# A transformer block on one core: the seam between its cross-attention and its latent attention is rearranged

## The edit

1. In the last group of stage 1 the weighted sums and output products of the four tiles go to eight different PSUM banks, and TensorE issues the weighted sum of tile t+1 ahead of the output product of tile t. VectorE does the low part of tile 0 ahead of the fourth tile's total and turn.
2. The statistics and the normalisation of stage 2's first group are computed at the end of stage 1.
3. The fold's weights are copied once within device memory early in stage 1, and loaded from there near its end into the room of stage 1's `wq` and `wkv`, which stage 2 uses afterwards for `xT` and `cqT`.
4. Stage 2 folds first, then transposes; the fold's evictions come first on ScalarE and VectorE, then those of the other two weights, then those of `xT`.

```diff
+    end_pv = [pv_ps, ring[0], ring[1], ring[2]]
+    end_out = [out_ps, s_ps[0], s_ps[1], ring[3]]
...
         @block.sync   # cross_attention
             load_context(2)
+            sp.dma_start(wdq_dram, d["ls_WdqT"].rearrange("p h k -> p (h k)")).then_inc(s["wd_copied"], 16)
+            sp.dma_start(wdk_dram, d["ls_WdkT"].rearrange("p h k -> p (h k)")).then_inc(s["wd_copied"], 16)
...
             sp.dma_start(x_in[:, :, :], x1_v[0]).then_inc(carried["x1_in"], 16)
+            sp.wait_ge(s["q_mm"], G * HC)
+            sp.wait_ge(s["wd_copied"], 32)
+            sp.dma_start(wide.bitcast(F32).rearrange("p a b c -> p (a b c)"), wdq_dram).then_inc(carried["wdq_in"], 16)
             store(G - 2)
             residual(G - 1)
+            sp.wait_ge(s["v_mm"], G * TG)
+            sp.dma_start(narrow.bitcast(F32).rearrange("p a b -> p (a b)"), wdk_dram).then_inc(carried["wdq_in"], 16)
...
         @block.scalar
             def out_high(g, t):
                 act.wait_ge(s["pv_mm"], (g + 1) * TG + t + 1)
+                if isinstance(g, int) and g == G - 1:
+                    act.wait_ge(s["out_mm"], g * TG + t)
...
             exponent(G - 1, 3)
+            expand(G - 1, 1)
+            out_high(G - 1, 0)
+            expand(G - 1, 2)
+            out_high(G - 1, 1)
+            expand(G - 1, 3)
+            out_high(G - 1, 2)
+            out_high(G - 1, 3)
+            act.wait_ge(s["xT_lo"], G * HC)
+            act.wait_ge(s["next_stats"], 1)
             for t in range(TG):
-                if t > 0:
-                    expand(G - 1, t)
-                out_high(G - 1, t)
+                nc.scalar.activation(xT_in[:, t, :], x_in[:, t, :], ACT.Identity, bias=nbias[:, t:t + 1], scale=rstd[:, t:t + 1])
...
         @block.vector
             total(G - 1, 2)
             turn(G - 1, 2)
+            out_low(G - 1, 0)
             total(G - 1, 3)
             turn(G - 1, 3)
+            dve.wait_ge(carried["x1_in"], 16)
+            for t in range(1, TG):
+                out_low(G - 1, t)
+                nc.vector.bn_stats(st[:, t - 1, :], x_in[:, t - 1, :])
+                add(G - 1, t - 1)
+            nc.vector.bn_stats(st[:, TG - 1, :], x_in[:, TG - 1, :]).then_inc(s["next_moments"], 1)
...
+            rsqrt(nc, step, rstd[:, :], tmp[:, :], var[:, :])
+            step(nc.vector.scalar_tensor_tensor(nbias[:, :], mv[:, :, 0], -1.0, rstd[:, :], ALU.mult, ALU.mult))
+            dve.nop().then_inc(s["next_stats"], 1)
+            add(G - 1, TG - 1)
...
         @block.tensor
+            weighted(G - 1, 0)
             for t in range(TG):
-                weighted(G - 1, t)
+                if t < TG - 1:
+                    weighted(G - 1, t + 1)
                 outputs(G - 1, t)
...
 # latent_scores
-    xT = [sb(f"ls_xT{i}", [P, HC, GW], F32R) for i in range(2)]
+    xT = [wide[:, i] for i in range(2)]
-    cqT = [sb(f"ls_cqT{i}", [P, QC, GW], F32R) for i in range(2)]
+    cqT = [narrow[:, i].rearrange("p (c q) -> p c q", c=QC) for i in range(2)]
...
-            sp.dma_start(wdq_st, d["ls_WdqT"]).then_inc(s["wdq_in"], 16)
-            sp.dma_start(wdk_st, d["ls_WdkT"]).then_inc(s["wdq_in"], 16)
...
             def weights_high():
-                act.wait_ge(s["wc_in"], 16)
-                nc.scalar.copy(wc[0][:, :, :], wc_st).then_inc(s["wc_hi"], 1)
                 for n in range(QC * 4):
...
+                act.wait_ge(s["wc_in"], 16)
+                nc.scalar.copy(wc[0][:, :, :], wc_st).then_inc(s["wc_hi"], 1)
...
             def body(g, back, ahead):   # ScalarE; VectorE likewise
+                if first(g):
+                    weights_high()
                 for t in range(TG):
...
-                if first(g):
-                    weights_high()
...
-            for t in range(TG):
-                normalise(0, t)
+            act.nop().then_inc(s["xn"], TG)
...
         @block.tensor
-            pe.wait_ge(s["const_in"], 48)
...
             def body(g, back):
+                if first(g):
+                    fold()
+                    pe.wait_ge(s["const_in"], 48)
                 for t in range(TG):
...
                 if first(g):
-                    fold()
                     pe.wait_ge(s["wc_lo"], 1)
```

More of the change, by code:

```diff
@@ L138, in columns_of, with cross_attention @@
     return view[:, g * GW:(g + 1) * GW] if isinstance(g, int) else view[:, bass.ds(g * GW, GW)]
-def cross_attention(nc, sb, pb, sem, d, x1_dram, front, carried):
+def cross_attention(nc, sb, pb, sem, d, x1_dram, wdq_dram, wdk_dram, front, wide, narrow, carried):
     x_v = d["x"].rearrange("(g t p) d -> g p t d", t=TG, p=P)
@@ L153, in cross_attention @@
     stage = sb("xa_stage", [P, HC, H], F32)
-    wq = [sb(f"xa_wq{i}", [P, HC, H], F32R) for i in range(2)]
-    wkv = [sb(f"xa_wkv{i}", [P, 2 * H], F32R) for i in range(2)]
+    wq = [wide[:, i] for i in range(2)]
+    wkv = [narrow[:, i] for i in range(2)]
     wo = [sb(f"xa_wo{i}", [P, HC, H], F32R) for i in range(2)]
@@ L178, in cross_attention @@
     tmp = sb("xa_tmp", [P, TG], F32)
+    nbias = sb("xa_nb", [P, TG], F32)
     ring = [pb(f"xa_ring{i}", [P, H], F32) for i in range(4)]
@@ L185, in cross_attention @@
     k_ps = [s_ps[0], s_ps[1], pv_ps, out_ps]
+    end_pv = [pv_ps, ring[0], ring[1], ring[2]]
+    end_out = [out_ps, s_ps[0], s_ps[1], ring[3]]
     names = """const_in wkv_in wq_in wo_in x_in xT_in ctx_in xres_in x1_out zeroed averaging mean_mm centred wq_hi wq_lo w_hi w_lo moments stats ctx_hi ctx_lo
         xT_hi xT_lo q_mm q_sb k_mm k_bd v_mm v_sb s_mm s_read s_max s_sub s_exp s_rec s_prob pT expanded
-        pv_mm o_hi o_lo out_mm x1 ln_step sm_step settled""".split()
+        pv_mm o_hi o_lo out_mm x1 ln_step sm_step settled next_moments next_step next_stats wd_copied""".split()
     s = {n: sem("xa_" + n) for n in names}
@@ L196, in first, with pv_of, out_of @@
         return isinstance(g, int) and g == 0
+    def pv_of(g, t):
+        return end_pv[t] if isinstance(g, int) and g == G - 1 else pv_ps
+    def out_of(g, t):
+        return end_out[t] if isinstance(g, int) and g == G - 1 else out_ps
     def heads(a):
@@ L387, in out_high @@
                 act.wait_ge(s["pv_mm"], (g + 1) * TG + t + 1)
-                nc.scalar.copy(oT[0][:, :, :], pv_ps[:, :].rearrange("p (c q) -> p c q", c=HC)).then_inc(s["o_hi"], 1)
+                if isinstance(g, int) and g == G - 1:
+                    act.wait_ge(s["out_mm"], g * TG + t)
+                nc.scalar.copy(oT[0][:, :, :], pv_of(g, t)[:, :].rearrange("p (c q) -> p c q", c=HC)).then_inc(s["o_hi"], 1)
             def body(g, back, ahead):
@@ L517, in out_low @@
                 dve.wait_ge(s["o_hi"], g * TG + t + 1)
-                nc.vector.tensor_tensor(oT[1][:, :, :], pv_ps[:, :].rearrange("p (c q) -> p c q", c=HC),
+                nc.vector.tensor_tensor(oT[1][:, :, :], pv_of(g, t)[:, :].rearrange("p (c q) -> p c q", c=HC),
                                         oT[0][:, :, :].bitcast(F32), ALU.subtract).then_inc(s["o_lo"], 1)
@@ L524, in add @@
                 dve.wait_ge(s["out_mm"], g * TG + t + 1)
-                nc.vector.tensor_tensor(xres[:, t, :], out_ps[:, :], xres[:, t, :], ALU.add).then_inc(s["x1"], 1)
+                nc.vector.tensor_tensor(xres[:, t, :], out_of(g, t)[:, :], xres[:, t, :], ALU.add).then_inc(s["x1"], 1)
             def body(g, back, ahead):
@@ L568, in _ @@
             turn(G - 1, 2)
+            out_low(G - 1, 0)
             total(G - 1, 3)
             turn(G - 1, 3)
-            for t in range(TG):
-                out_low(G - 1, t)
-                add(G - 1, t)
+            dve.wait_ge(carried["x1_in"], 16)
[4 more added lines that the diff above has]
+            nc.vector.bn_stats(st[:, TG - 1, :], x_in[:, TG - 1, :]).then_inc(s["next_moments"], 1)
+            dve.wait_ge(s["next_moments"], 1)
+            step = Steps(dve, s["next_step"], 0)
+            for t in range(TG):
+                last = nc.vector.bn_aggr(mv[:, t, :], st[:, t, :])
+            step(last)
+            step(nc.vector.tensor_scalar(var[:, :], mv[:, :, 1], LN_EPS, None, ALU.add))
+            rsqrt(nc, step, rstd[:, :], tmp[:, :], var[:, :])
+            step(nc.vector.scalar_tensor_tensor(nbias[:, :], mv[:, :, 0], -1.0, rstd[:, :], ALU.mult, ALU.mult))
+            dve.nop().then_inc(s["next_stats"], 1)
+            add(G - 1, TG - 1)
         @block.tensor
@@ L632, in weighted @@
                     pe.wait_ge(s["v_sb"], g * TG + TG)
-                pe.wait_ge(s["o_lo"], g * TG + t + 1)
+                if isinstance(g, int) and g == G - 1:
+                    pe.wait_ge(s["o_lo"], g * TG + 1)
+                else:
+                    pe.wait_ge(s["o_lo"], g * TG + t + 1)
                 for m in range(HC):
@@ L637, in weighted @@
                         h = m * HJ + j
-                        last = nc.tensor.matmul(pv_ps[j * HD:(j + 1) * HD, m * P:(m + 1) * P],
+                        last = nc.tensor.matmul(pv_of(g, t)[j * HD:(j + 1) * HD, m * P:(m + 1) * P],
```

(38 more changed lines are left out.)

## What the kernel has to compute

```python
x = x + xattn(layernorm(x), ctx_512, Wq, Wkv_expand, Wout)   # 16 heads of 32
x = x + attn(layernorm(x), W_cq, q_scale, W_dq_nope, ...)    # latent attention
x = x + ffn(layernorm(x), ...)                               # 8 experts, top 2, and a shared one

def attn(x, ...):
    norm_q = rmsnorm(x @ W_cq, q_scale)          # 256 wide
    q_nope = norm_q @ W_dq_nope                  # 16 heads of 128
    q_rope = rope(norm_q @ W_dq_rope)            # 16 heads of 64
    norm_kv = rmsnorm(x @ W_ckv, kv_scale)       # 128 wide
    k_nope = norm_kv @ W_dk_nope
    ...
```

## The kernel as it stood

| | before |
|---|---|
| median of 3 runs | 1969.19 us (1969.08 to 1974.52) |
| the profiled execution's own time | 1972.03 us |
| span of the profiled execution | 1970.1 us |
| TensorE busy over the span | 1756.2 us (89%) |
| VectorE, ScalarE, GpSimd busy | 1010.8, 791.2, 542.3 us |
| mean granted TensorE clock | 0.954 |
| TensorE busy in 310 to 350 us / 350 to 370 us | 21.62 us of 40 / 11.96 us of 20 |

### Profiler output for the unedited kernel

The page is one execution under the profiler, slowest core; times in us unless marked ns, Lnnn a source line. Parts: engine busy times, 40 slices in busy tenths (PEclk is TensorE's granted clock), DMA queues, the critical chain, the costliest instruction groups (busy, mean ns, idle before and its releaser), DMA issues. The chain is left out here.

```text
span 1970.1 us, 30192 instructions
## 1 busy us (share of the span) xinstructions
PE 1756.2 (89%) x9884; PEld 1330.6 (68%) x9885; DVE 1010.8 (51%) x1988; ACT 791.2 (40%) x1442; POOL 542.3 (28%) x464
## 2 busy tenths in 40 slices
PE   5999997699999999759999999999842799999995
PEld 4777775677777777528888888888632566666663
DVE  5777774557777776754344344334349422223221
ACT  4676773444554554342332233232125122323231
POOL 6334331023333333410000000000016244444443
PEclk9999999799999999969999999999975899999998
DMA  5233321323322232474344244234043255555553
GB/s 186 103 119 112 120 104 65 130 70 112 112 76 86 83 98 83 133 222 101 82 114 110 65 124 124 54 110 124 28 188 122 47 93 93 93 95 96 92 94 64
DMA packets 109882, 203.19 MB, mean 103 GB/s; under 512 B 11152, under 2 KB 30352, under 8 KB 107408
## 3 DMA queue, kind: packets, MB, share of 16 engines
q1 hardware_dynamic: 93712, 164.90, 27.3%
q0 software_dynamic: 16128, 37.76, 10.5%
HBM read 122.40 MB, written 63.44 MB: 94 GB/s over the span
## 5 line engine op out<-in xcount | busy, mean ns | idle before, releaser
L1684 DVE TENSOR_TENSOR lv_oT<-lv_pv,lv_oT 128x512 fp32r<-128x512 f32 x128 | 88.2, 691 | 265.8 <-ACT lv_oT L1574 265.1
L1574 ACT CAST lv_oT<-lv_pv 128x512 fp32r<-128x512 f32 x128 | 75.1, 588 | 344.6 <-PE lv_pv L1826 344.5
L114 PE MATMUL lv_out<-lv_wvo,lv_oT 128*128 128x512 f32 x512 | 202.4, 395 | 0.0
L115 PE MATMUL lv_out<-lv_wvo,lv_oT 128*128 128x512 f32 x512 | 201.9, 394 | 0.0
L116 PE MATMUL lv_out<-lv_wvo,lv_oT 128*128 128x512 f32 x512 | 201.8, 394 | 0.0
L1536 POOL COPY front<-lv_x 128x512 f32<-128x512 f32 x32 | 18.5, 614 | 552.2 <-DMA out<-front 474.8
L2040 POOL DMA_INDIRECT out<-ex_y,ex_to_row x72 | 114.4, 1588 | 191.6 <-DMA out<-ex_y,ex_to_row 123.9
L2255 DVE TENSOR_TENSOR ex_gated<-ex_gu_ps,ex_gated 128x256 f32<-128x256 f32 x72 | 30.6, 425 | 221.3 <-ACT ex_gated L2112 221.3
L2329 PE MATMUL ex_y_ps<-ex_wd,ex_aT 128*128 x288 | 136.1, 595 | 0.9 <-DVE ex_aT L2263 0.6
L114 PE MATMUL ex_gu_ps<-ex_wgu,ex_hT 128*128 x288 | 121.1, 420 | 10.8 <-issue 6.5
L116 PE MATMUL ex_gu_ps<-ex_wgu,ex_hT 128*128 x288 | 114.0, 396 | 0.0
(11 more groups left out here) (310 smaller groups left out, 4394.6 us busy)
## 6 DMA issues: line engine op xcount, KB each, us to landing
lv_probs<-probs SPq DMA_DIRECT2D x96, 256.0 KB, 3.9
ls_qr<-ls_turned SPq DMA_DIRECT2D x128, 128.0 KB, 2.4
probs<-ls_parts SPq DMA_DIRECT2D x64, 256.0 KB, 2.3
front<-in_xT SPq DMA_DIRECT2D x8, 1024.0 KB, 5.6
front<-in_x SPq DMA_DIRECT2D x8, 1024.0 KB, 6.4
xa_xres<-in_x SPq DMA_DIRECT2D x8, 1024.0 KB, 5.2
front<-x SPq DMA_DIRECT2D x8, 1024.0 KB, 6.0
lv_xres<-x SPq DMA_DIRECT2D x8, 1024.0 KB, 8.1
```

The lines of the kernel that those rows point to most:

```text
L114: nc.tensor.matmul(out, a[0], b[0], start=first, stop=False)
L115: nc.tensor.matmul(out, a[0], b[1], start=False, stop=False)
L1574: nc.scalar.copy(oT[0][:, t % 2, :, b * S:(b + 1) * S], pv_ps[b % 2][:, :].rearrange("p (h q) -> p h q", h=NH)).then_inc(s["o_hi"], 1)
L1684: nc.vector.tensor_tensor(oT[1][part], pv_ps[b % 2][:, :].rearrange("p (h q) -> p h q", h=NH), oT[0][part].bitcast(F32), ALU.subtract).the ...
```

## On the chip

Run time stayed within half a per cent, down by 0.48%.

The changed kernel takes 1962.24 us (median of 17 runs, 1957.95 to 1968.26) against 1972.65 us for the kernel before (median of 17 runs, 1969.08 to 1975.45). The ratio is 0.9952, with a 95% interval of 0.9943 to 0.9962: faster by 7 to 11 us. In a second comparison it was 0.9932 (0.9908 to 0.9957), 1969.35 us (4 runs) against 1983.05 us (25 runs).

What follows compares the result with a forecast made beforehand. TensorE was taken to bound the steady groups but not the seam of the two stages. 6 us (stage 1) + 7 (stage 2) - 2 (half clock) gave 11 to 12 us off 1969.2: 1957.5 us, range 1953.5 to 1963.5.

Steps and rivals of the forecast that it cites:

- stage 1's last output product: Tail of stage 1: the last output product's end was put near 333.5 us instead of 341.6.
- a wait of 1.4 us stays: Last group of stage 1: oT is still single, so a wait of about 1.4 us stays.
- the banks only fill the waits: Last group of stage 1: free banks only put the 1.08 us of weighted sums into TensorE's waits.
- the statistics, partly ahead of the last addition: End of stage 1: stage 2's statistics, now partly ahead of the last addition, give 2 us back.
- the stage would end about 6 us earlier: Stage 1: with the shorter tail and the statistics' cost, it ends about 6 us earlier.
- 17.5 to 18 us from stage 2's start to the first latent product: Start of stage 2: 17.5 to 18 us to the first latent product instead of 25, 7 us saved.
- 2 us off for half clock: Before stage 2's first latent product: TensorE idles over 5 us, bringing half clock, some 2 us lost.
- the stage 2 term: Start of stage 2: folding at once brings the first latent product sooner, 7 us saved.
- The fold can start at once: Start of stage 2: the fold starts at once, at half clock for its first 4 us, taking about 10 us.
- the new order as the cause: Stage 2: xT's eviction stands behind the fold's evictions and both other weights' casts; TensorE idles over 5 us.
- The rival: Stage 1: copies (3 MB) and early loads starve TensorE, 17 us lost, about 1975 us; slower by over 0.3%: chance 0.03.

## Looking back

### Why the prediction came out as it did

The forecast was 1957.5 us (1953.5 to 1963.5), by 11 to 12 us taken off 1969.2 us; measured were 1962.24 us and a ratio of 0.9952, 9.5 us less. Of the 4.7 us between the two times, 3.5 us are the kernel before itself, which took 1969.19 us in the first three runs and 1972.65 us in 17.

The main cause of the gain is that the early fold weights and the early LayerNorm came together. The seam here is the time from the first weighted sum of stage 1's tail to the transposes of stage 2's second group, 105.01 us before. Before, stage 2 opened with two chains side by side: the load of the fold weights, 14.7 us from the stage's first transfer (346.19 us) to the fold (360.91), and LayerNorm and normalisation, 8.6 us to ScalarE's first free moment (354.8). Timelines of SyncE and ScalarE of the kernel before:

```profile
346.19 0.34 SPq L818 DMA_DIRECT2D ls_const<-in_const  x1
351.85 2.93 ACT L901 ACTIVATE front<-front,ls_nb,ls_rstd 128x512 f32<-128x512 f32 x4 [13.95 <-DVEq L1050]
```

The fold needs the end of the first chain and its evictions the end of the second. With the new end of stage 1 alone (banks and early LayerNorm) the seam shrank by 4.3 us (the kernel by 3.8 us, 0.9981), as TensorE waited 7.94 us for the load. With the early weights and the new order alone it grew by 3.0 us (1.0010, no clear change), as the fold's evictions waited for the normalisation until 355.7 us. With both it shrank by 12.2 us (0.9932 in the same comparison, 13.5 us). So 12.2 - (4.3 - 3.0), 11 us, exist only with both, or some 9.5 us if one allows for the half clock that the tail of the first of these kernels happened to have. That it is the LayerNorm, and not the rest of the new tail, shows the changed kernel with the LayerNorm alone put back in stage 2: its seam was 3.7 us shorter than before and not 12.2, and ScalarE's first eviction of the fold came 8.5 us into the stage instead of 3.1.

- The prediction said that stage 1's last output product would end near 333.5 us: it ended at 333.8. It said that a wait of 1.4 us stays and that the banks only fill the waits with the weighted sums of 1.08 us. With one bank each put back alone, the tail was 5.0 us longer and the kernel took 1976.04 us against 1983.05 before; 2.9 us of it is that filling. The rest was not in the forecast: some 1.4 us of half clock at the first output product (0.79 us), and 0.7 us since the residual's load, which ended at 324.5 us, held up the next tile. The half clock is not shown to be the work of the banks, as three kernels that kept them had it too.
- It said that the statistics, partly ahead of the last addition, cost 2 of the 8 us won in the tail, and that the stage would end about 6 us earlier. Stage 2's first transfer moved from 346.19 to 339.95 us, of which 0.4 us had been won before the tail. With the LayerNorm put back in stage 2, the last output product's start lay 7.55 us before stage 2's first transfer instead of 9.18, so the statistics cost 1.6 us there.
- It counted 17.5 to 18 us from stage 2's start to the first latent product instead of 25, 7 us saved. This is the term that was mis-sized: it was 16.6 us (339.95 to 356.55) against 25.1 before, so 8.5 us saved. The last constant had landed when ScalarE's first eviction began, at 343.06 us, 3.1 us into the stage.
- It took 2 us off for half clock before the latent products. TensorE idled 5.75 us there and the first product took 0.71 us instead of 0.45; from it to the first rope query product it was 15.07 us instead of 13.21, 1.9 us lost. The granted clock was 0.50 in 356.6 to 360.5 us and 1.00 in 361 to 365 us. The Trainium skill, TensorE: Matmul & The Clock Gate, Part 1: The HAM clock gate, says that the gate is throttled by default and that activity releases it; the trace agrees, with the 0.50 and the 1.00. The same section says that the number of slow products at a kernel's start varies from run to run; inside these kernels, behind the same idle 5.75 us, it varied too, with 10 to 14 latent products of over 0.5 us in five traces.
- What the forecast did not see is that the stage 2 term hangs on the early LayerNorm. It began its count with "The fold can start at once" and gave the 7 us as one sum, without saying that neither half pays alone. With the LayerNorm back in stage 2 and all else as changed, the seam was 8.5 us longer, 1.4 us of it half clock at the first output product, and the kernel took 1973.68 us against 1978.25 before, a gain of 4.6 us. The sum still came out since both parts were in the change.
- The forecast named the new order as the cause of the idle 5.75 us, but not that it need not be paid. With the old order kept and the early weights in the rope weight's room, the first latent product came at full clock, and the seam was 1.9 us shorter than in the changed kernel; the totals (0.9924 against 0.9952 and 0.9932) cannot tell the two apart. The new order is what the choice of xT's room asks for, as the fold must have read the weights before xT is written there.
- The rival, that copies and early loads starve stage 1 by 17 us, did not come up: the tail began at 312.84 and 313.65 us in two traces of the changed kernel, against 313.26 before. Four other kernels with the copies began it at 313.80 to 315.16 us, and the one without them at 312.99. From the load of x just ahead of the copies to the tail it was 261.4 to 262.4 us with them and 261.2 to 261.3 without, so they may cost up to 1 us; that they are the cause was not tested.

Between the seam's 12.2 us and the 9.5 us of the first comparison lie some 3 us whose cause stays open. A part is which execution was traced: that of the changed kernel took 1959.82 us, 2.4 us below its median, that of the kernel before 1972.03 us, 0.6 us below its own. The changed kernel's executions spread over 10 us there (1957.95 to 1968.26), and the second comparison gave 13.5 us with a wide interval. Stage 4 does not show the gap: it took 391.7 us before and 391.6 us after in the two traces of the first comparison.

### What to carry to other kernels

At a stage's start, list the chains that must all end before the first product, here weights and LayerNorm, each with its own length. Shortening one is worth only its lead over the next, and a change of both can be worth far more than the sum of the two alone. An engine queue in order then decides the rest: put what the next product needs ahead of what is needed later, even if the first operation on TensorE starts later for it. When one weight's staging room forces a bad order, look for another room that is written late.

### What the runs showed of the hardware

- The same pair of waits before the first output product (1.87 to 1.89 us, a weighted sum, 0.25 or 0.26 us) was followed by full clock in both traces of the changed kernel (first product 0.50 us) and by half clock in three others with the same instructions there (0.76, 0.79 and 0.79 us); with the latter the next tile's product came about 1.5 us later (6.0 to 6.1 instead of 4.59 us after the first). What decided between them the traces do not show. So a difference of 1.5 us between two single traces of this seam is no evidence of a cause. One line at half clock, timeline of TensorE with stage 2 in the old order:

```profile
318.11 0.79 PE L114 MATMUL xa_out<-xa_wo,xa_oT 128*128 128x512 f32 x1 [0.26 <-DVE xa_oT L544]
```

- The load of 896 KB for the latent weight took 12.3 us to land at stage 2's start behind 3 MB of fold weights, and 5.3 us without them. Three small loads, of 208, 1 and 0.5 KB, took 2.1 to 2.3 us each to land, the last of them issued 0.9 us into the stage; the last of them set ScalarE's first eviction at 3.1 us in the changed kernel. The Trainium skill, DMA: Bandwidth & Descriptors, Anatomy of one DMA — SWDGE (gpsimd) path, gives about 2.0 us for setup and completion whatever the size, for transfers issued by GpSimd; the 0.5 KB load, issued by SyncE, took 2.2 us and lies near it.
- One and the same kernel before took 1972.65 us (17 runs), 1983.05 us (25 runs) and 1978.25 us (12 runs) in three comparisons, the last two on two different chips. The changed kernel's two traces differ by 10.2 us in span and by 9.5 us in stage 4 alone. Stage 4, from its first transpose to its last, took 391.6 and 391.7 us in the two traces of the first comparison, 400.7 to 402.1 us in the four of the second, and 396.4 and 398.0 us in the two of the third: it differs far more from comparison to comparison than from kernel to kernel. Why was not tested.
